# The two transposes of the last block's inner values, moved directly behind the four of the next block's rows

### Which function is being tuned?

```python
def _L0_ffn_ref(hidden_states, w_gate, w1_e, w3_e, w2_e, w1_s, w3_s, w2_s):
    ...
    weights, idx = _gate(x, w_gate)          # top 4 of 16 experts per token
    combine = (jax.nn.one_hot(idx, E, dtype=x.dtype) * weights[..., None]).sum(1)
    g = jax.nn.silu(jnp.einsum('th,efh->tef', x, w1_e))
    u = jnp.einsum('th,efh->tef', x, w3_e)
    routed = jnp.einsum('tef,ehf,te->th', g * u, w2_e, combine)
    ...
```

### What was edited?

In the loop's body on TensorE the call that transposes the inner values of block b - 1 now stands ahead of the first half of the up product of block b, directly behind the call that transposes the rows of block b + 1. It stood between the two halves. Nothing else differs.

```diff
                 if more:
                     turn_rows(b + 1, (turn + 1) % 4, 2 * rounds + (turn + 1) // 4 + 1)
+                turn_hidden(b - 1, 1 - s)
                 up(b, turn, rounds + 1, 0)
-                turn_hidden(b - 1, 1 - s)
                 up(b, turn, rounds + 1, 1)
                 down(b - 1, 1 - s)
```

### Where does the old version spend its time?

How to read it: one execution, slowest core, us unless ns; L and a number is a source line. 1 busy time by engine, 2 the same in 40 slices (tenths; PEclk the granted TensorE clock), 3 DMA queues, 4 the chain that set the end, 5 groups by cost and what they waited for, 6 DMA issues and landing times. The chain is left out here.

```text
span 1958.6 us, 37683 instructions
## 1 busy us (share of the span) xinstructions
PE 1762.5 (90%) x11140; PEld 1457.2 (74%) x11141; DVE 1212.9 (62%) x1893; ACT 759.1 (39%) x1164; POOL 719.1 (37%) x892
## 2 busy tenths in 40 slices
PE   5888999999999999667985999999999999997992
PEld 4677777887778877456974788888888888877982
DVE  4687777777777777399961444444444444445876
ACT  3656666666666666311111222222222222221110
POOL 2344333333333333208911222222222222207776
PEclk8999999999999999678997999999999999998996
DMA  4355454444454544441213555555556445538987
GB/s 158 124 207 196 174 176 162 162 162 162 166 174 175 175 150 181 184 182 44 87 54 118 180 197 206 180 172 174 172 186 224 172 172 172 180 143 310 312 275 225
DMA packets 104521, 343.82 MB, mean 176 GB/s; under 512 B 12544, under 2 KB 14592, under 8 KB 99072
## 3 DMA queue, kind: packets, MB, share of 16 engines
q1 hardware_dynamic: 77216, 211.87, 30.5%
q0 software_dynamic: 27232, 131.09, 20.0%
HBM read 610.30 MB, written 132.12 MB: 379 GB/s over the span
## 5 line engine op out<-in xcount | busy, mean ns | idle before, releaser
L63 PE MATMUL up_ps<-expert_weights,rows_t 128*128 x1728 | 469.2, 409 | 11.0 <-DMA expert_weights<-weights_low 10.3
L63 PEld LDWEIGHTS up_ps<-expert_weights,rows_t 128*128 128x128 f32 x1728 | 305.8, 190 | 66.1 <-issue 15.5
L1371 POOL DMA_INDIRECT rows<-xn_rows,token_of_place x144 | 145.5, 1010 | 223.0 <-PE rows_ps L1407 192.2
L63 PE MATMUL down_ps<-expert_weights,hidden_t 128*128 x864 | 222.4, 392 | 1.0 <-DVE hidden_t L1521 1.0
L730 DVE TENSOR_TENSOR probs<-probs,bound 128x1024 f32<-128x1024 f32 x128 | 175.4, 1402 | 67.6 <-ACT probs L548 65.7
L63 PE MATMUL attend_scores<-q_diag,k_t 128*128 128x512 f32 x768 | 200.1, 412 | 1.3 <-ACT probs L548 1.3
L63 PEld LDWEIGHTS down_ps<-expert_weights,hidden_t 128*128 128x128 f32 x864 | 158.6, 188 | 41.3 <-issue 1.3
L302 POOL TENSOR_TENSOR o_t<-o_all,o_t 128x256 fp32r<-128x256 f32 x64 | 47.0, 734 | 354.9 <-ACT o_t L577 354.9
L63 PEld LDWEIGHTS attend_scores<-q_diag,k_t 128*128 128x128 f32 x768 | 148.3, 198 | 33.1 <-issue 2.2
L297 POOL TENSOR_TENSOR expert_part_low<-expert_part,expert_part_high 128x1536 fp32r<-128x1536 f32 x36 | 144.8, 4022 | 75.2 <-ACT expert_part_high L582 75.2
L1602 POOL DMA_INDIRECT picked_rows<-sorted_y,place_of x128 | 145.6, 1138 | 71.8 <-issue 38.7
(11 more groups left out here) (189 smaller groups left out, 2978.2 us busy)
## 6 DMA issues: line engine op xcount, KB each, us to landing
expert_weights<-weights_high POOLq DMA_DIRECT2D x144, 1536.0 KB
expert_weights<-weights_low POOLq DMA_DIRECT2D x144, 1536.0 KB
sorted_y<-result SPq DMA_DIRECT2D x144, 256.0 KB, 2.1
expert_part<-in_w_experts SPq DMA_DIRECT2D x36, 768.0 KB, 6.4
weights_high<-expert_part_high SPq DMA_DIRECT2D x36, 768.0 KB, 3.3
weights_low<-expert_part_low SPq DMA_DIRECT2D x36, 768.0 KB, 4.0
ctx_in<-in_ctx_t SPq DMA_DIRECT2D x16, 512.0 KB, 3.8
x_in<-in_x SPq DMA_DIRECT2D x16, 512.0 KB, 6.1
```

The lines of the kernel that those rows point to most:

```text
L63: instruction = nc.tensor.matmul(out, left, right, start=(first and n == 0 and k == 0), stop=(last and n == len(pairs) - 1 and k == 2))
L1371: pool.indirect_dma_start(rows[:, b % 4, :], None, xn2_rows, bass.IndirectOffsetOnAxis(ap=plan["token"][:, b:b + 1], axis=0), bounds_check ...
```

### How long did it take before?

| | before |
|---|---|
| time, median of 3 runs | 1963.78 us (1962.54 to 1964.86) |
| span of the profiled execution | 1958.6 us |
| PE busy over the span | 1762.5 us (90%) |
| DVE, ACT, POOL busy over the span | 62%, 39%, 37% |
| `up_ps` matmuls (L63) | 1728 of 409 ns mean |
| `down_ps` matmuls (L63) | 864 of 392 ns mean |
| 1200 to 1400 us (experts): PE, DVE, ACT, POOL busy | 199.89, 91.98, 55.47, 50.50 us |
| 1200 to 1400 us: granted clock, DMA share | 1.00, 0.54 |

### What was expected?

TensorE was taken to bound the expert stage: six transposes 0.58 us plus matmul groups 4.15 make a pass of 4.73, 0.09 less than 4.82, or 13 us in 143 passes, giving 1951 us, range 1936 to 1967.

### Did it help?

New time over old: 1.0164, so slower.

The kernel became slower: 1995.22 us against 1964.32 us of the kernel before in the same comparison, a ratio of 1.0164 (95% interval 1.0146 to 1.0183). The forecast was 1951 us.

A forecast was written before the change was run, and what follows sets the result against it.

The forecast's parts named there:

- TensorE bounds the expert stage, at the full clock, so only its order counts.: Expert stage: TensorE shows 199.89 us of work in 200 at granted clock 1.00; all 143 loop passes change alike.
- Six transposes in a row take 0.58 us up to the first up matmul.: Four row transposes plus the inner pair behind them: 0.58 us, 0.09 more than the pair shows where it stood.
- The two up halves fall from 2.93 to 2.76 us, and the down product from 1.40 to 1.39: Matmul groups beside the transposes: with one switch each way gone, put at 1.43, 1.33 and 1.39 us.
- The earlier transposes do not wait.: Moved inner pair: input ready at 1405.82, ahead of the row transposes at 1406.10; the pair would come 0.4 us later still.
- The strongest way to the other side: Up halves keep 1.46 to 1.47 us, leaving 0.09 us of longer transposes: 1977 us; slower by over 0.2% had chance 0.17.

### Why was the prediction wrong?

The forecast was 1951 us, 13 us less than the kernel before; the change cost 31 us instead. The main cause: the moved call begins with a wait for the inner values, and those are ready only 0.25 us ahead of the row transposes. What stands behind that wait in TensorE's order starts late, above all the register load of the weight slot (the place of the expert's weights in on-chip memory) for the next up half. In the trace of the changed kernel that load starts 0.05 us after the inner values are ready, in the median of 79 passes. A load costs about 0.65 us in series, measured by doing it twice (1.11 to 1.13 us from the inner values to the up half's first weight load became 1.76). The transposes run while it is under way, but are too short to cover it, and TensorE's weight loads stood idle for 0.29 us in each of 143 passes (23.0 us in 79 passes by the waits of the trace), some 41 us. With the load alone moved ahead of the wait the kernel took 1951.66 us, 0.9953 of the kernel before; with the wait alone taken away, the load left where it was, 1952.51 us. The change as made took 1.0164 of the kernel before, so moving the load was worth 2.1%, again some 41 us.

Point by point:

- *TensorE bounds the expert stage, at the full clock, so only its order counts.* The clock was right: the granted clock stayed at 1.00. The rest held for the kernel before and no longer for the changed one. There a round trip set the pass: up product, ScalarE, VectorE, the wait, the slot load, and the next up product. From the up halves' first weight load to the end of the inner values it took 3.90 us (1405.51 to 1409.41), and 1.13 from there to the next. PE was still busy for 197.13 us of 200.
- *Six transposes in a row take 0.58 us up to the first up matmul.* Wrong for the change as made, right without the stall. With the slot load ahead of the wait the six took 0.57 us; in the changed kernel 0.87.
- *The two up halves fall from 2.93 to 2.76 us, and the down product from 1.40 to 1.39, as one switch each way between matmuls and transposes is gone.* Right in direction, but the relief was oversized for the halves: they took 2.85, a gain of 0.08 where 0.17 was forecast. The forecast charged to the switches all that six matmuls took above 1.28 us. But even in the middle of a run the matmuls start 0.22 to 0.24 us apart, where 1.28 us for six would be 0.21. The switch shows in the first matmul behind transposes, which the next one follows after 0.31 us, and one such step was saved. The down product took 1.37.
- *The earlier transposes do not wait.* True as it stands, and this is the step that failed. The pair started 0.44 us behind the start of the row transposes, four steps of 0.11 us, with no delay. But the check went only as far as whether the data would be there for the transposes. It did not ask when TensorE gets past the wait, nor what follows behind it, and put that at nothing in the sum. In the old place, behind the first up half, the wait held nothing up: in one pass of the kernel before the inner values were ready at 1400.93, and the slot load behind their wait ran at 1401.82, under the first up half (from 1401.64). The first half's own slot load stood ahead of the wait and ran under the down product. Behind the new place it cost 0.29 us a pass. The timeline leaves register instructions out; the code shows the load, and so does the profile when it is asked for the load's source line (TENSOR_LOAD, 303 ns in the median, with 151 and 18 ns of register instructions behind it).
- *The strongest way to the other side: the halves keep their length without the transposes between them, 1977 us.* That did not happen: the halves gave back 0.08 us. The kernel became slower by another way, one that the forecast had not named.

The sum put right, from the start of the row transposes on: 0.44 for these, 0.43 for the pair with the exposed load, 2.85 and 1.37 make 5.09 us, against 4.82 before, 0.27 more. In 143 passes that is 39 us by these two passes. They are not quite the mean: from the first to the last group of row transposes it is 707.0 us before and 738.6 after, 31.6 us more, and the medians of the times differ by 31 us. The same sum with the load moved ahead is 4.78 us, 0.04 less than before, 6 us in 143 passes. The other part of its 9.6 us gain fits the stalls of 0.2 to 0.3 us that the kernel before has where its loop turns, in one pass of eight (2.5 us in 400, some 4 us in the stage), and that the trace with the load moved ahead does not show. Why they vanish was not tried.

What stays open is why TensorE's sequencer, which reads its instructions in order, is held by this wait. The Trainium skill, page "Perfetto Trace Analysis", section "Tensor Engine Instruction (MATMUL, LD_WEIGHTS)", says that a matmul's semaphore wait takes place in a wait queue while the sequencer goes on to the next instruction. By that the load could have run past the wait. The trace shows that it did not: it started 0.05 us behind the inner values, and taking the wait away freed it (0.43 us from the pair to the up matmuls became 0.13). The same page of the Trainium skill, section "Sequencer-only Instruction (DRAIN, etc)", says that a sequencer-only instruction waits in the sequencer itself. The order of events here is as if the wait were of that kind; no run tells whether it is, or whether something behind it in the queue stops the sequencer.

### What carries over to other kernels?

A wait delays more than the instruction that needs it: when a call with a wait is moved forward, list what comes behind it on that engine, register loads and address arithmetic included, and ask whether there is enough long work ahead to hide them. Put such loads ahead of the wait; here that one line turned a change that cost 1.6% into one that gains 0.5%. Two short transposes cover little (0.11 us each, against 0.65 for a load). In the kernel before, the first up half stood ahead of the wait: the inner values were ready by then, and the load behind the wait ran under its six matmuls.

### What did the runs show of the hardware that was not expected?

- A register load from on-chip memory on TensorE, with the instructions that go with it, costs 0.63 to 0.65 us when it is exposed, nearly as much as three of the up matmuls (0.24 us each from start to start). In the timeline it is only "issue" idle time of the next weight load.
- A semaphore wait ahead of two transposes held back the register load behind them: the load started 0.05 us after the inner values were ready, though the transposes themselves were still to come.
- A busy share near 100% can hide such a stall: PE was busy for 197.13 us of 200 in the changed kernel, and 945 matmuls started where the kernel before started 992.
- Twelve matmuls in one run are only 0.08 us cheaper than two runs of six with transposes between them: they took 2.84 to 2.85 us, against 2.93 us in two runs (the 0.13 us of the transposes left out).
